# A two-layer gated cross-attention model on one core: maxima in a PSUM bank, and Pool no longer ordered around VectorE's subtraction

## The chip, the core and the metric

The kernel runs on one core of a Trainium2 chip, as one program for all five engines: TensorE (PE in the profile), VectorE (DVE), ScalarE (ACT), GpSimd (POOL) and SyncE (SP). Each engine has its own list of instructions and takes them in the order in which they are written. Engines wait for one another through counting semaphores. The metric is the time of one execution on the device, in microseconds (us). Lower is better.

## The reference, cut to what matters

The input is x, of shape 2 x 512 x 128. Four steps follow one another, and each is gated and added to x: a cross-attention over 77 context tokens, a quantised feed-forward, a second cross-attention with a mask, and a last layer (convolution, self-attention, mixture of experts). The change lies in the third step alone:

```python
x = x + jnp.tanh(g_xattn[1]) * _L1_xattn_ref(ctx_1024, _layernorm(x, axis=-1), mask_BxSxS2_fk1, ...)

def _L1_xattn_ref(key, query, mask, w_q, w_k, w_v, w_o):
    q = jnp.einsum('blj,njd->bnld', query, w_q)
    k = jnp.einsum('blj,njd->bnld', key, w_k)
    v = jnp.einsum('blj,njd->bnld', key, w_v)
    score = jnp.einsum('bnid,bnkd->bnik', q, k) / sqrt_d
    m = mask[:, None]
    score = score * m + NEG * (1.0 - m)
    attn = jax.nn.softmax(score, axis=-1)
    out = jnp.einsum('bnij,bnjk->bnik', attn, v)
    out = jnp.einsum('bnlj,njk->blk', out, w_o)
    return out
```

There are 16 heads and 77 keys, so a row of scores has 16 x 77 = 1232 numbers.

## The kernel before, in words

The 1024 rows of x are cut into T = 8 tiles of 128 rows. In the second cross-attention, `cross(1)` on each engine, tile number i is called u = 8 + i, since the semaphores count on from the first cross-attention. One tile goes through these steps:

1. TensorE, line L1000: the scores of all 16 heads into PSUM banks 0 to 2 (**scores**).
2. VectorE, L1389: scores times the mask, from PSUM into one of NP = 4 buffers of `Pb`, in SBUF (**mask product**). It counts up `cx_free`.
3. GpSimd, L513 (`masked`): adds `negm`, which is NEG where the mask is 0 (**mask sum**). For tile 0 VectorE does it itself, at L1472. It counts up `cx_add`.
4. VectorE, L1417: the negated maximum of each head into `mx` (**row maximum**).
5. VectorE, L1425 (`shift`): adds the negated maxima of 11 of the 16 heads to `Pb` in place (**subtraction**, 847 numbers). It counts up `cx_sub`. Both of its inputs, `Pb` and `mx`, lie in SBUF.
6. ScalarE, L692 and L695: the exponentials; its L692 does the other 5 heads from `Pb` and `mx` itself.
7. VectorE, L1432 and L1436: the sums of the rows and their reciprocals (**sums**, **reciprocal**). The last counts up `cx_rec`.
8. GpSimd, L484 (`norm`): multiplies by the reciprocals (**normalisation**).
9. TensorE, L1027: ten transposes into banks 3 to 5 (**turn**); ScalarE, L679, copies them to SBUF.
10. TensorE, L1040: ten accumulating products with the values into bank 6 or 7, by turns (**output**).
11. VectorE, L1443: adds the gated output to x (**residual**). It counts up `cx_res`.

The order of each engine's work is written out by hand. In lap k VectorE does: subtraction of tile k, mask product of tile k+2, row maximum of tile k+1, sums and reciprocal of tile k, residual of tile k-3. Lap 0 also holds a layernorm's last steps (L1356 to L1368) behind the subtraction, and lap 7 holds a layernorm (`ln(3, 0)`, L1344 to L1368) around its sums. GpSimd does mask sum of tile 1, and then for each tile k the normalisation of tile k-1 and the mask sum of tile k+2. TensorE does scores of tile i, turn of tile i-4, output of tile i-5; scores end with tile 7.

Two waits keep GpSimd and VectorE's subtraction apart. GpSimd waits for the subtraction of tile k before its two operations, and the subtraction waits until GpSimd is through with them:

```python
                if u < 2 * T:
                    pool.wait_ge(cx_sub, u + 1)
...
                    dve.wait_ge(cx_add, min(i + 2, T) if i else 1)
```

Behind the eighth tile the self-attention of the last layer begins. VectorE cuts q and k into parts (L1509, L1514), adds a bias to v (L1519), and then does the residuals of tiles 6 and 7 and a layernorm (`ln(3, 1)`). The parts go through DRAM and come back as `Qst` and `Kst` (queue `qk_stacks`). TensorE transposes the layernorm's result (L863), does two of three taps of a convolution (L960), and then the first products of the self-attention (L1114), whose maxima VectorE takes (L1672, and L1680 for a rounding of eight of them).

Of the kernel before, what the change touches and what calls it, by code (L numbers as in the profile page):

```python
# [24 lines left out]
def flamingo_gated_two_layers(nc, x, ctx_1024, mask, g_xattn, g_ffn, cross_w, ffn_w, conv_w, conv_b, wqkv, bqkv, wo,  # L25
                              bo, ln1_g, ln1_b, gate_w, gate_b, w1, b1, w2, b2, ln2_g, ln2_b, out):
    B, S, D = x.shape
    KEYS = ctx_1024.shape[1]
    P = 128
    T = B * S // P  # L30
# [6 lines left out]
    DVE_HEADS = HEADS - 5  # L37
# [29 lines left out]
    with ExitStack() as stack:  # L67
# [3 lines left out]
        def sem(name):  # L71
            return stack.enter_context(nc.semaphore(name))

        ps = stack.enter_context(nc.psum_tensor("ps", [P, 8, 512], F32))
# [4 lines left out]
        x_sb = sb("x_sb", [P, T, D])  # L79
# [35 lines left out]
        tg = sb("tg", [P, 4])  # L115
# [121 lines left out]
            sem("moe_" + n) for n in ("h", "relu", "scaled", "y", "sum", "turned"))  # L237
        o_done, stored = sem("o_done"), sem("stored")
        last_gate = sem("last_gate")
        x1_pool = sem("x1_pool")  # L240


# [11 lines left out]
        CBANK = [[0, 1, 2, 0, 1], [7, 4, 5, 7, 6]]  # L254

        def tr_bank(n, b):
            return CBANK[b][0] if n == 3 else {(0, 0): 2, (1, 1): 6, (2, 0): 3}.get((n, b), 7)


        JOBS = ([("ctx", 0, 0)] + [("Q", 0, i) for i in range(2)] + [("K", 0, i) for i in range(3)]  # L260
# [36 lines left out]
        def ev(i):  # L297

            return i + 1 - sum(j <= i for j in DVE_JOBS)

        def pairs_of(i):
            return range(3 * i, min(3 * i + 3, PAIRS))
# [155 lines left out]
        def _(pool):  # L458
# [54 lines left out]
                pool.tensor_tensor(pv, pv, negm[:, t, :].unsqueeze(1).to_broadcast([P, HEADS, KEYS]), ALU.add)\  # L513
                    .then_inc(cx_add, 1)


            masked(T + 1)
            for u in range(T, 2 * T + 1):
                if u < 2 * T:
                    pool.wait_ge(cx_sub, u + 1)  # L520
                if u > T:
                    norm(u - 1)
                if u + 2 < 2 * T:
                    masked(u + 2)
# [330 lines left out]
        def _(pe):  # L855
# [118 lines left out]
            def cross(l):  # L974
# [3 lines left out]
                for i in range(T + lag + 1):  # L978
# [54 lines left out]
                    if i > lag:  # L1033
                        j = i - lag - 1
                        u, b = l * T + j, j // TB
                        pe.wait_ge(cx_pte, u + 1)
                        if j >= 2:
                            pe.wait_ge(cx_res, u - 1)
                        for r in range(RT):
                            last = pe.matmul(ps[:, 6 + u % 2, 0:D], PT[:, u % 2, r * P:(r + 1) * P], VO[:, b, r, :],  # L1040
                                             start=(r == 0), stop=(r == RT - 1))
                        last.then_inc(cx_o, 1)
                        if l and i == T + lag - 1:
                            conv(0, 3)
# [294 lines left out]
        def _(dve):  # L1339
# [36 lines left out]
            def cross(l):  # L1376
# [17 lines left out]
                def shift_banks(i):  # L1394
# [10 lines left out]
                    if i >= NP:  # L1405
# [5 lines left out]
                    dve.tensor_tensor(dst[:, H0:HEADS], rest, m[:, H0:HEADS].unsqueeze(2)  # L1411
                                      .to_broadcast([P, HEADS - H0, KEYS]), ALU.subtract).then_inc(cx_sub, 1)

                def row_max(i):
                    u = T + i
                    dve.wait_ge(cx_add, i + 1)
                    dve.tensor_reduce(mx[:, u % 2, :], heads(Pb[:, u % NP, 0:HK]), AX.X, ALU.max, negate=True)\  # L1417
                       .then_inc(cx_max, 1)

                def shift(i):  # L1420
                    u = T + i
                    src = heads(Pb[:, u % NP, 0:HK])
                    dve.wait_ge(cx_max, u + 1)
                    dve.wait_ge(cx_add, min(i + 2, T) if i else 1)
                    dve.tensor_tensor(src[:, 0:DVE_HEADS], src[:, 0:DVE_HEADS], mx[:, u % 2, 0:DVE_HEADS].unsqueeze(2)  # L1425
                                      .to_broadcast([P, DVE_HEADS, KEYS]), ALU.add).then_inc(cx_sub, 1)

                def sums(i):
# [9 lines left out]
                def residual(i):  # L1438
                    u = l * T + i
                    if u == 0:  # L1440
                        dve.wait_ge(tg_done, 1)
                    dve.wait_ge(cx_o, u + 1)
                    dve.scalar_tensor_tensor(x_sb[:, i, :], ps[:, 6 + u % 2, 0:D], tg[:, l:l + 1], x_sb[:, i, :],  # L1443
                                             ALU.mult, ALU.add).then_inc(cx_res, 1)

                if l == 0:
# [410 lines left out]
```

## Time and profile before

| | |
|---|---|
| time, median of 3 runs | 457.96 us (457.01 to 462.29) |
| profiled execution, its own time | 459.18 us |
| its span, from the first to the last instruction | 457.4 us |
| mean granted clock of TensorE | 0.950 of full speed |
| busy: PE, DVE, ACT, POOL | 402.2, 303.3, 233.5, 91.8 us |

The second cross-attention runs from about 126 to 199 us of the span. A time behind an instruction is when it started, in us from the start of the span. In these views an engine's next instruction can start a little ahead of the printed end of the last one, so a lap is best read from start to start.

### The profile page before, as it was taken

What the parts mean: (1) busy time and instruction counts of PE and PEld (TensorE: products, weight loads), DVE (VectorE), ACT (ScalarE), POOL (GpSimd) and SP (SyncE); (2) the same over time, 40 slices, a digit from 0 to 9 for tenths busy, and PEclk for the clock granted to TensorE, in tenths of its full rate; (3) what the DMA queues carried; (4) which work ended last, traced back from release to release, by engine and by line L of the source; (5) the groups of instructions that cost most, each with busy time, mean ns of one, the idle gap of its engine ahead of it and who ended that gap; (6) DMA issues with size and microseconds to landing.
All of it is one profiled execution on the core that took longest, in us unless ns stands there. A gap on an engine that the chain in (4) does not pass through costs nothing.

```text
span 457.4 us, 5698 instructions
## 1 busy us (share of the span) xinstructions
PE 402.2 (88%) x2004; PEld 219.6 (48%) x2004; DVE 303.3 (66%) x557; ACT 233.5 (51%) x464; POOL 91.8 (20%) x65
## 2 busy tenths in 40 slices
PE   8999997947886886889899998799999999999994
PEld 8686896426754575683212222223234444343441
DVE  3788876599889889357888888771124643564344
ACT  3855455686344666421077777657824443424330
POOL 5028740000026776123600000040000000000000
PEclk9999999875999999999679999979989999999999
DMA  7945000000002300064423000000101111110200
GB/s 237 233 114 185 2 0 1 0 0 2 0 1 88 96 1 1 1 175 102 118 74 88 2 1 2 2 2 1 49 23 47 35 35 43 28 41 29 69 0 23
DMA packets 24449, 22.32 MB, mean 49 GB/s; under 512 B 9519, under 2 KB 18869, under 8 KB 24421
## 3 DMA queue, kind: packets, MB, share of 16 engines
q1 hardware_dynamic: 23592, 21.34, 16.9%
q0 software_dynamic: 160, 0.39, 0.3%
q8 instruction: 16, 0.26, 0.3%
q10 hardware_dynamic: 669, 0.23, 0.2%
q14 instruction: 12, 0.10, 0.1%
HBM read 18.12 MB, written 3.70 MB: 48 GB/s over the span
## 4 chain that ended last, share of the span: by engine, by line
PE 63%; DVE 18%; POOL 7%; ACT 5%; issue 3%; DMA 2%; SPq 0%; DVEq 0%; ACTq 0%; POOLq 0%
PE ps L1233 13%; PE ps L1244 12%; PE ps L1137 7%; PE ps L1125 5%; PE ps L1040 4%; POOL reg L513 3%; PE ps L993 3%; PE ps L1114 3%; POOL reg L484 2%; ACT reg L775 2%; DVE nm L1672 2%; PE ps L1027 2%; DVE reg L1425 2%; PE ps L921 2%; PE ps L1074 1%
## 5 line engine op out<-in xcount | busy, mean ns | idle before, releaser
L1672 DVE TENSOR_REDUCE nm<-ps 128x2 f32<-128x1024 f32 x64 | 75.9, 1219 | 17.5 <-PE ps L1114 17.0
L775 ACT ACTIVATE reg<-ps 128x512 f32<-128x512 f32 x128 | 69.1, 600 | 34.4 <-PE ps L1125 34.4
L1755 DVE TENSOR_TENSOR reg<-reg,ffnT 128x512 f32<-128x512 f32 x64 | 42.8, 690 | 49.7 <-ACT reg L819 35.5
L819 ACT ACTIVATE reg<-ps,cols 128x512 f32<-128x512 f32 x64 | 43.6, 687 | 60.9 <-PE ps L1233 60.9
L1233 PE MATMUL ps<-xT,wreg 128*128 128x512 f32 x128 | 61.7, 608 | 0.0
L1244 PE MATMUL ps<-reg,wreg 128*128 128x512 f32 x128 | 59.5, 608 | 0.0
L1125 PE MATMUL ps<-prep,Kst 50*128 50x512 bf16 x128 | 40.9, 410 | 3.8 <-ACT reg L775 3.8
L484 POOL TENSOR_TENSOR reg<-reg,sr 128x1232 f32<-128x1232 f32 x16 | 35.9, 2249 | 22.4 <-DVE sr L1436 13.6
L1244 PEld LDWEIGHTS ps<-reg,wreg 128*128 128x128 f32 x128 | 24.3, 194 | 29.8 <-issue 28.3
L1040 PE MATMUL ps<-vreg,reg 128*128 128x128 f32 x320 | 38.3, 275 | 0.0
L1040 PEld LDWEIGHTS ps<-vreg,reg 128*128 128x128 f32 x320 | 37.0, 192 | 0.7 <-issue 0.7
L1137 PE MATMUL ps<-reg,prep 128*9 128x512 f32 x256 | 35.5, 627 | 1.9 <-ACT OT L784 1.0
L1233 PEld LDWEIGHTS ps<-xT,wreg 128*128 128x128 f32 x128 | 21.2, 189 | 31.9 <-ACT reg L819 18.6
L1114 PE MATMUL ps<-Kst,prep 48*128 48x512 bf16 x128 | 29.1, 426 | 2.3 <-DVE nm L1672 1.9
L679 ACT ACTIVATE reg<-ps 128x1280 f32<-128x1280 f32 x16 | 19.7, 1230 | 18.5 <-PE ps L1027 18.5
L1125 PEld LDWEIGHTS ps<-prep,Kst 50*128 50x128 bf16 x128 | 10.0, 96 | 32.3 <-ACT reg L775 25.9
L1027 PE MATMUL ps<-ident,reg 128*128 128x128 f32 x160 | 20.2, 273 | 5.6 <-POOL reg L484 3.8
L1114 PEld LDWEIGHTS ps<-Kst,prep 48*128 48x128 bf16 x128 | 6.7, 97 | 35.6 <-issue 18.5
L1000 PE MATMUL ps<-areg,xT 128*128 128x512 f32 (+1 forms) x48 | 18.4, 519 | 5.7 <-DVE reg L1389 4.9
L1027 PEld LDWEIGHTS ps<-ident,reg 128*128 128x128 f32 x160 | 18.1, 141 | 7.8 <-POOL reg L484 4.1
L513 POOL TENSOR_TENSOR reg<-reg,negm 128x1232 f32<-128x1232 f32 x7 | 18.7, 2677 | 14.8 <-DVE reg L1389 14.8
L695 ACT ACTIVATE reg<-reg 128x1232 f32<-128x1232 f32 (+1 forms) x16 | 17.1, 1069 | 8.4 <-DVE reg L1425 7.9
(204 smaller groups left out, 577.0 us busy)
## 6 DMA issues: line engine op xcount, KB each, us to landing
ffnT<-probs_d SPq DMA_DIRECT2D x16, 256.0 KB, 3.1
wreg<-in_L_ffn_w SPq DMA_DIRECT2D x1, 2048.0 KB, 10.5
qk_stacks<-reg SPq DMA_DIRECT2D x8, 192.0 KB, 2.9
prep<-qk_stacks SPq DMA_DIRECT2D x6, 192.0 KB, 3.7
Kst<-qk_stacks SPq DMA_DIRECT2D x6, 192.0 KB, 4.7
wreg<-in_L_xattn_w_q SPq DMA_DIRECT2D x2, 512.0 KB, 6.6
wreg<-in_L_xattn_w_k SPq DMA_DIRECT2D x2, 512.0 KB, 7.9
wreg<-in_L_xattn_w_v SPq DMA_DIRECT2D x2, 512.0 KB, 8.0
```

Source lines behind the costliest of these rows:

```text
L484: pool.tensor_tensor(pv, pv, sr[:, r, :].unsqueeze(2).to_broadcast([P, HEADS, KEYS]), ALU.mult)\
L775: act.activation(Eb[:, n % NE, :], ps[:, e_bank("scores", n), :], ACT.Exp, scale=SH ** -0.5)\
L819: act.activation(hT[:, y % 2, c, :], ps[:, 2 + n % 2, :], ACT.Relu, bias=cols[:, y % E * EC + c:y % E * EC + c + 1]).then_inc(m_relu, 1)
L1027: last = pe.transpose(tbank[:, r * P:(r + 1) * P], Pb[:, u % NP, r * P:(r + 1) * P], ident[:])
L1040: last = pe.matmul(ps[:, 6 + u % 2, 0:D], PT[:, u % 2, r * P:(r + 1) * P], VO[:, b, r, :], start=(r == 0), stop=(r == RT - 1))
L1114: mm = pe.matmul(ps[:, bank + h, :], Qst[rows, b, 2 * quad + p, t * P:(t + 1) * P], Kst[rows, b, 2 * quad + p, :], start=True, stop=True)
L1125: pe.matmul(ps[:, bank, :], Kst[rows, b, 2 * quad + j // 2, t * P:(t + 1) * P], Qst[rows, b, 2 * quad + j // 2, :], start=True, stop=True) ...
L1137: last = pe.matmul(ps[32 * j:32 * j + SH + 1, 6, :], Vaug[:, b * TB + t, 4 * quad + j, :], Eb[:, (4 * g + j) % NE, :], start=(t == 0), sto ...
L1233: pe.matmul(ps[:, 2 + n % 2, :], w1_sb[:, y % E, c * P:(c + 1) * P], xT[:, y // E * S:(y // E + 1) * S], start=True, stop=True).then_inc(m ...
L1244: mm = pe.matmul(bank, w2_sb[:, e * EC + c, :], hT[:, y % 2, c, :], start=False, stop=(e == E - 1 and c == EC - 1))
L1672: dve.tensor_reduce(nm[:, it % 2, 2 * p:2 * p + 2, t], ps[:, bank:bank + 2, :], AX.X, ALU.max, negate=True).then_inc(a_max, 1)
L1755: dve.tensor_tensor(hT[:, y % 2, c, :], hT[:, y % 2, c, :], pbc[:, y % PB], ALU.mult).then_inc(m_scaled, 1)
```

## The change

The negated maxima of 11 heads are copied by VectorE from `mx` into PSUM bank 7, and the subtraction reads them from there, behind a semaphore of their own (`cx_banked`). The subtraction no longer waits for GpSimd's next mask sum, and GpSimd no longer waits for the subtraction. Since bank 7 is taken, every output of the second cross-attention goes to bank 6, so that the output of tile j waits for the residual of tile j-1, where it waited for that of tile j-2. One transpose of a layernorm's result moves from bank 7 to bank 6.

```diff
         def tr_bank(n, b):
-            return CBANK[b][0] if n == 3 else {(0, 0): 2, (1, 1): 6, (2, 0): 3}.get((n, b), 7)
+            return CBANK[b][0] if n == 3 else {(0, 0): 2, (1, 1): 6, (2, 0): 3, (2, 1): 6}.get((n, b), 7)
...
+        def out_bank(u):
+
+            return 6 if u >= T else 6 + u % 2
...
             masked(T + 1)
             for u in range(T, 2 * T + 1):
-                if u < 2 * T:
-                    pool.wait_ge(cx_sub, u + 1)
                 if u > T:
                     norm(u - 1)
...
                         pe.wait_ge(cx_pte, u + 1)
-                        if j >= 2:
+                        if l and j:
+                            pe.wait_ge(cx_res, u)
+                        elif j >= 2:
                             pe.wait_ge(cx_res, u - 1)
                         for r in range(RT):
-                            last = pe.matmul(ps[:, 6 + u % 2, 0:D], PT[:, u % 2, r * P:(r + 1) * P], VO[:, b, r, :],
+                            last = pe.matmul(ps[:, out_bank(u), 0:D], PT[:, u % 2, r * P:(r + 1) * P], VO[:, b, r, :],
                                              start=(r == 0), stop=(r == RT - 1))
...
+                banked = ps[:, 7, 0:DVE_HEADS]
...
                     dve.wait_ge(cx_max, u + 1)
-                    dve.wait_ge(cx_add, min(i + 2, T) if i else 1)
-                    dve.tensor_tensor(src[:, 0:DVE_HEADS], src[:, 0:DVE_HEADS], mx[:, u % 2, 0:DVE_HEADS].unsqueeze(2)
+                    dve.tensor_copy(banked, mx[:, u % 2, 0:DVE_HEADS]).then_inc(cx_banked, 1)
+                    dve.wait_ge(cx_banked, i + 1)
+                    dve.tensor_tensor(src[:, 0:DVE_HEADS], src[:, 0:DVE_HEADS], banked.unsqueeze(2)
                                       .to_broadcast([P, DVE_HEADS, KEYS]), ALU.add).then_inc(cx_sub, 1)
...
-                    dve.scalar_tensor_tensor(x_sb[:, i, :], ps[:, 6 + u % 2, 0:D], tg[:, l:l + 1], x_sb[:, i, :],
+                    dve.scalar_tensor_tensor(x_sb[:, i, :], ps[:, out_bank(u), 0:D], tg[:, l:l + 1], x_sb[:, i, :],
                                              ALU.mult, ALU.add).then_inc(cx_res, 1)
```

The added lines move the numbers of lines behind them: the subtraction L1425 becomes L1434, the copy is L1432, the row maximum L1417 becomes L1425, the mask product L1389 becomes L1393, the sums L1432 become L1441, the reciprocal L1436 L1445, the residual L1443 L1452; GpSimd's mask sum L513 becomes L518 and its normalisation L484 L489.

VectorE's list before, from the reciprocal of lap 3 to the row maximum of lap 4 (a tensor left of the arrow is written, those right of it are read; in brackets the semaphores that the row waits for, as in the names above; `reg` holds `Pb`, `ps` is PSUM):

```order
L1436 RECIPROCAL sr<-sm 128x16 [waits cx_norm,cx_sum]
L1443 SCALAR_TENSOR_TENSOR x_sb<-ps,tg,x_sb 128x128 [waits cx_out]
L1425 TENSOR_TENSOR reg<-reg,mx 128x847 [waits cx_masked,cx_max]
L1389 TENSOR_TENSOR reg<-ps,mask_sb 128x1232 [waits cx_turned,cx_scores]
L1417 TENSOR_REDUCE mx<-reg 128x16 [waits cx_masked]
```

And the same place after:

```order
L1445 RECIPROCAL sr<-sm 128x16 [waits cx_norm,cx_sum]
L1452 SCALAR_TENSOR_TENSOR x_sb<-ps,tg,x_sb 128x128 [waits cx_out]
L1432 COPY ps<-mx 128x11 [waits cx_max]
L1434 TENSOR_TENSOR reg<-reg,ps 128x847 [waits cx_maxima_in_bank]
L1393 TENSOR_TENSOR reg<-ps,mask_sb 128x1232 [waits cx_turned,cx_scores]
L1425 TENSOR_REDUCE mx<-reg 128x16 [waits cx_masked]
```

The subtraction has one row more ahead of it and no longer waits for `cx_masked`, which GpSimd counts up. GpSimd's list before, from its first mask sum:

```order
L513 TENSOR_TENSOR reg<-reg,negm 128x1232 [waits cx_free,negm_done]
L513 TENSOR_TENSOR reg<-reg,negm 128x1232 [waits cx_free,cx_shifted]
L484 TENSOR_TENSOR reg<-reg,sr 128x1232 [waits cx_rec,cx_shifted]
L513 TENSOR_TENSOR reg<-reg,negm 128x1232 [waits cx_free]
L484 TENSOR_TENSOR reg<-reg,sr 128x1232 [waits cx_rec,cx_shifted]
```

And after:

```order
L518 TENSOR_TENSOR reg<-reg,negm 128x1232 [waits cx_free,negm_done]
L518 TENSOR_TENSOR reg<-reg,negm 128x1232 [waits cx_free]
L489 TENSOR_TENSOR reg<-reg,sr 128x1232 [waits cx_rec]
L518 TENSOR_TENSOR reg<-reg,negm 128x1232 [waits cx_free]
L489 TENSOR_TENSOR reg<-reg,sr 128x1232 [waits cx_rec]
```

The order of GpSimd's operations is the same. A normalisation now waits only for the reciprocals that it reads, and a mask sum only for the mask product.

## Rows read from the trace of the kernel before

**Rows 1.** Chain of waits, second cross-attention: start us, us, engine, tile, line.
```profile
149.72 1.05 DVE reg L1425
...
155.73 1.05 DVE reg L1425
...
156.85 2.25 POOL reg L484
159.10 2.56 POOL reg L513
...
173.79 1.04 DVE reg L1425
```

**Rows 2.** VectorE in order of time, lap 3: start us, us, instruction [idle before, releaser].
```profile
155.73 1.04 DVE L1425 TENSOR_TENSOR reg<-reg,mx 128x847 f32<-128x847 f32 x1 [1.05 <-POOL reg L513]
156.69 1.43 DVE L1389 TENSOR_TENSOR reg<-ps,mask_sb 128x1232 f32<-128x1232 f32 x1
158.04 1.42 DVE L1417 TENSOR_REDUCE mx<-reg 128x16 f32<-128x1232 f32 x1
159.38 1.02 DVE L1432 TENSOR_REDUCE sm<-reg 128x11 f32<-128x847 f32 x1
160.44 0.25 DVE L1436 RECIPROCAL sr<-sm 128x16 f32<-128x16 f32 x1
160.61 0.26 DVE L1443 SCALAR_TENSOR_TENSOR x_sb<-ps,tg,x_sb 128x128 f32<-128x128 f32 x1
```

**Rows 3.** TensorE in order of time, the scores of two laps.
```profile
158.27 2.31 PE L1000 MATMUL ps<-areg,xT 128*128 128x512 f32 x6 [0.38 <-DVE reg L1389]
...
164.29 1.10 PE L1000 MATMUL ps<-areg,xT 128*128 128x512 f32 x2 [0.39 <-DVE reg L1389]
```

**Rows 4.** VectorE and GpSimd in order of time, where both work in SBUF at once.
```profile
134.74 3.23 POOL L513 TENSOR_TENSOR reg<-reg,negm 128x1232 f32<-128x1232 f32 x1 [11.78 <-DVE reg L1389]
135.44 2.54 DVE L1356 TENSOR_TENSOR lnt<-lnt 128x4 f32<-128x4 f32 x1
...
178.45 0.86 DVE L1344 BATCH_NORM_STATS2 st<-x_sb 128x6 f32<-128x128 f32 x4
178.61 2.25 POOL L484 TENSOR_TENSOR reg<-reg,sr 128x1232 f32<-128x1232 f32 x1 [1.45 <-DVE reg L1425]
179.76 1.12 DVE L1349 SCALAR_TENSOR_TENSOR lnt<-mv 128x4 f32<-128x4 f32 x1
```

**Rows 5.** Single lines over the whole span: duration in ns, min/median/max.
```profile
L513 POOL TENSOR_TENSOR reg<-reg,negm x7: 2578/2585/3226, 134.7 to 171.1; 128x1232 f32<-128x1232 f32 x7
L1349 DVE SCALAR_TENSOR_TENSOR lnt<-mv x10: 161/162/1119, 5.6 to 353.4; 128x4 f32<-128x4 f32 x10
L1389 DVE TENSOR_TENSOR reg<-ps,mask_sb x8: 1431/1434/1442, 128.8 to 168.7; 128x1232 f32<-128x1232 f32 x8
L1472 DVE TENSOR_TENSOR reg<-reg,negm x1: 1443/1443/1443, 130.3 to 130.3; 128x1232 f32<-128x1232 f32 x1
```

**Rows 6.** TensorE and VectorE in order of time, the end of the stage.
```profile
196.92 2.40 PE L1040 MATMUL ps<-vreg,reg 128*128 128x128 f32 x20
...
197.82 0.34 DVE L1443 SCALAR_TENSOR_TENSOR x_sb<-ps,tg,x_sb 128x128 f32<-128x128 f32 x1
...
205.19 1.99 PE L960 MATMUL ps<-xTp,convT 128*128 128x512 f32 x4 [0.69 <-ACT xTp L590]
...
207.53 0.39 PE L1114 MATMUL ps<-Kst,prep 48*128 48x512 bf16 x2 [0.35 <-DMA Kst<-qk_stacks]
```

**Rows 7.** GpSimd and VectorE in order of time, self-attention's first maxima.
```profile
217.53 2.12 POOL L545 TENSOR_TENSOR raw<-raw,reg 128x1024 f32<-128x1024 f32 x1
217.55 2.13 DVE L1680 CAST Mst<-nm 128x16 bf16<-128x16 f32 x1
...
226.81 1.23 DVE L1672 TENSOR_REDUCE nm<-ps 128x2 f32<-128x1024 f32 x1 [0.47 <-PE ps L1114]
```

**Rows 8.** One stretch: us, each engine's busy us, granted clock, DMA share, GB/s.
```profile
223.00:227.00 4.00, 4.00 (x11) 1.52 (x10) 2.93 (x4) 0.00 (x0) 1.62 (x1) 0.50 0.85 236
```

More of the change, by code:

```diff
@@ L239, in flamingo_gated_two_layers @@
         last_gate = sem("last_gate")
+        cx_banked = sem("cx_maxima_in_bank")
         x1_pool = sem("x1_pool")
```

## The prediction

> **What bounds the kernel now.** I read the chain of waits first, for the stretch of the change, then each engine's list in order of time, then single lines. The chain in the second cross-attention is the same four steps over and over [rows 1]: the subtraction on VectorE, GpSimd's normalisation (2.25 us), GpSimd's mask sum (2.56 us), the next subtraction. The reader is to see a ring between two engines in which nothing overlaps: 1.05 + 2.25 + 2.56 and the gaps between them make the 6.01 us from 149.72 to 155.73. Four such laps, 149.72 to 173.79, take 24.07 us. VectorE is not full in them: it stood idle 1.05 us ahead of the subtraction of lap 3 [rows 2], until GpSimd was done. TensorE waits too, 0.38 us a lap, for VectorE [rows 3]: its own work is 164.29 - 158.27 - 0.39 = 5.63 us a lap.
>
> Why two engines were kept apart is seen where they are not [rows 4, 5]. GpSimd's first mask sum began while a subtraction ran and took 3.23 us; its median is 2.585. The next VectorE instruction, of four numbers, has two inputs in SBUF; it took 2.54 us, until GpSimd was through (134.74 + 3.23 = 137.97; 135.44 + 2.54 = 137.98). L1349, 0.16 us elsewhere, took 1.12 and ended with GpSimd's normalisation. So a VectorE instruction with two SBUF inputs and a GpSimd operation exclude each other, and whoever is second stands still. The mask product has one input in PSUM: it starts at 156.69, GpSimd's normalisation at 156.85 [rows 1, 2], neither is lengthened, and all eight mask products lie between 1.431 and 1.442 us.
>
> **The change, part by part.**
>
> *The subtraction reads PSUM.* It then has one SBUF input, as the mask product has. No row shows this very form (the SBUF operand comes first here, second there), so I bound it: 1.04 us as now, or held for a whole GpSimd operation, which is the second rival. The nearest row, the mask product, is not held, and I take that. As for the price of a PSUM operand, the mask product took 1.434 us and the same size with both inputs in SBUF 1.443 [rows 5]: nothing. The Trainium skill (VectorE: DVE Perf Modes, "The TRN2 errata") has a rule that speaks against it: its table gives PSUM-source instructions 62 cycles more of fixed cost than SBUF-source ones at 0.96 GHz. By that, as an estimate, each subtraction would cost 0.06 us more, some 0.4 us in all, and the time would be 454.6; rows 5 do not show it.
>
> *The copy of 11 maxima* is new, eight times. No row shows it. The nearest are 0.16 us for four numbers [rows 5] and 0.25 us for 16 reciprocals [rows 2], and a dependent instruction starts 0.04 us behind the end of the last (159.38 + 1.02 to 160.44). So it takes a slot of 0.20 to 0.29 us; a plain copy is nearer the first, and I take 0.20.
>
> *The waits between the subtraction and GpSimd go.* VectorE's lap is then its own work, start to start [rows 2]: subtraction 0.96, mask product 1.35, row maximum 1.34, sums 1.06, reciprocal 0.17, residual about 0.17 (as behind the reciprocal), copy 0.20: 5.25 us. What is late next? GpSimd needs 2.25 + 2.58 = 4.83 us a lap and is not. Its mask sum of tile k+3 starts when VectorE's mask product is through, in lap k+1, and is read by the row maximum in lap k+2, some 2.6 us after it ends. TensorE needs 5.63 us, which is more than 5.25, but only for three laps (scores of tiles 5, 6, 7 with turn and output beside them). At the first of them its scores are ready about 1.05 us before VectorE wants them; 0.38 us a lap is lost, and 0.29 us is left at the third. So it is VectorE's lap that counts. The first of the four laps has no residual (0.17 us less): 4 x 5.25 - 0.17 = 20.83 against 24.07, a gain of **3.24**.
>
> *Ahead of these laps* the first mask sum is no longer held by a subtraction: 2.58 for 3.23 us, and the held instruction of rows 4, on whose layernorm the next scores hang, is free **0.65** earlier. It is still held, by the mask sum itself.
>
> *Behind them* one more copy comes ahead of the last subtraction: **-0.20**. L1349 was held for 0.96 us by the normalisation of tile 6. That one now starts at its reciprocal, not behind the last subtraction, and ends about 2.58 us after the reciprocal began (0.25 + 0.08 + 2.25). L1349 comes 0.17 + 0.17 + 0.20 + 0.96 + 1.31 = 2.81 us after it (the last from 178.45 to 179.76 [rows 4]). So it is free by 0.23 us: **+0.96**. Up to here 0.65 + 3.24 - 0.20 + 0.96 = **4.65**, at the layernorm that leads to the convolution and the parts of q and k.
>
> *One output bank.* The output of tile j now waits for the residual of tile j-1. Inside the laps that residual is done before TensorE is through with scores and turn; a wait of some tenths without consequence stands at the first output without scores. At the end it bites [rows 6]: the last output started at 196.92, but the residual of tile 6, which stands behind the cut of q and k and the bias of v on VectorE, ended at 197.82 + 0.34 = 198.16. Queued behind the output on TensorE are the transposes of the last layernorm and the convolution; VectorE's last residual and that layernorm wait too. All of it comes 198.20 - 196.92 = 1.28 us later, against the rest. The self-attention's first products waited 0.35 us for a DMA after the convolution's two taps (205.19 + 1.99 = 207.18, then 207.53). That cover is used up, and the rest, **-0.93**, is lost: these products then wait for TensorE's own taps, not for the DMA.
>
> Sum: 4.65 - 0.93 = **3.72 us**. From 207.53 on each step starts from the one before it (products, maxima, products), and I carry the whole amount to the end. Against the profiled execution's 459.18 that gives 455.5; it lies 1.2 us above the median of the three runs, 457.96, so on that footing **454.2**. With copies of 0.29 us it is 0.7 us less gain, 454.9. A change of 2%, 9.2 us, is about what a measurement of this kernel can tell from none; this one is 0.8%.
>
> **The rivals.**
>
> *A hold further on falls away (faster).* In the self-attention's beginning VectorE's rounding L1680 started 0.02 us after a GpSimd subtraction and was held 2.13 us [rows 7]. Both lists hang on the same products, so their distance stays nearly as it is, and 0.02 us decides who is second. If the rounding is first, about 1.96 us are won. Right behind it TensorE's granted clock is 0.50, the lower level of 1.2 GHz [rows 8]; ahead of the drop it had stood idle waiting for that rounding. In the slow stretch VectorE waits 0.47 us for each pair of products; with four of these saved, 1.9 us more. Time: 450.3 to 452.2. For it: the margin is tiny. Against: nothing moves the two against each other by design, and the three timed runs may hold both outcomes already.
>
> *The subtraction still excludes GpSimd (slower).* Then the change doesn't do what it says. The normalisation starts about 0.31 us after the reciprocal begins, the subtraction wants to start at 0.54 and stands until 0.31 + 2.25 = 2.56. A lap becomes 5.25 + 2.02 = 7.27 us against 6.01, 5.0 us lost in four laps; the 0.96 of L1349 may stay, and with the copies and the output bank, some 4 to 6 us are lost: 462 to 464. It decides from the point where the printed subtraction is longer than about 1.8 us, since a lap has 0.76 to lose. Against it: eight mask products, none held. For it: operands in the other order are not shown. The Trainium skill (SBUF — State Buffer, "Who interferes with whom") says that an instruction with at most one SBUF input, outside the two-port modes, does not contend; by that rule, this rival falls.
>
> *The gain is won in the stage and lost behind it (no change).* The self-attention is fed by DMAs through DRAM and by the two engines' first laps; if a transfer or a clock drop that sits elsewhere sets its start, the time is 456 to 459. For it: 0.93 of 4.65 us is already lost there by my own sum. Against: those transfers are issued by engines that are themselves earlier.
>
> **How the numbers follow.** My forecast, a gain of 2.5 to 4.7 us (453.3 to 455.5, or up to 456 where the copy is dear), 0.64; the fallen hold 0.14; no change 0.14; the subtraction still excluded 0.06; something else 0.02. The predicted time is the forecast's, 454.2. The range runs to 450.3 less half a us for the spread of the runs on the fast side, and over most of the no-change case on the other: 449.8 to 458.6. It leaves out the excluded subtraction, and ends of the others. Faster by over 2% (below 448.8) needs the fallen hold and more than its price: 0.04. Slower by over 2% (above 467.1) needs more than the second rival gives: 0.02. Within 2%: 0.94.
>
> **What would show it.** Right: the printed subtraction is 1.04 us beside running GpSimd operations; laps of about 5.25 us; copies of 0.16 to 0.25; L1349's counterpart 0.16; the convolution's transposes 4.65 us earlier; the last output waiting 1.28 us for a residual; the first self-attention products 3.7 us earlier, released by TensorE's taps. Wrong: subtractions of 2 us or more; laps above 5.6, set by TensorE; the first products waiting for the DMA as before.

## The result and the profile after

| | before | changed |
|---|---|---|
| median of 22 runs each, us | 457.5 (452.7 to 462.29) | 455.5 (448.29 to 456.13) |
| mean of these 22 | 457.15 | 453.33 |
| ratio, 95% interval | | 0.9849 [0.982, 0.9877] |
| profiled execution, us (span) | 459.18 (457.4) | 456.13 (454.3) |

By the ratio, the changed kernel is faster by 1.5%, about 6.9 us; I had forecast 0.8%, 3.72 us. The ratio is made from the fast runs of each kernel: of the changed kernel, whose times lie near 449.5 and near 455.7 us, these are almost only the first, of the kernel before nearly all. The plain means differ by 3.82 us. So the 6.9 us are partly a matter of which executions stand side by side, and the size is read below from stages of profiles, and from several executions of each kernel.

The profiled execution after, in the stage. First the chain of waits (start us, us, engine, tile, line):

```profile
148.71 0.93 DVE reg L1434
...
153.80 0.93 DVE reg L1434
...
159.07 1.04 DVE reg L1434
...
164.47 1.04 DVE reg L1434
...
169.87 1.04 DVE reg L1434
```

Between these rows no piece is GpSimd's any more; in [rows 1] the normalisation and the mask sum stood between every two subtractions. The laps are 5.09, 5.27, 5.40 and 5.40 us, 21.16 together, where before they were 24.07. VectorE's and GpSimd's lists in one lap, answering to [rows 2]:

```profile
158.70 0.26 DVE L1452 SCALAR_TENSOR_TENSOR x_sb<-ps,tg,x_sb 128x128 f32<-128x128 f32 x1
158.87 2.25 POOL L489 TENSOR_TENSOR reg<-reg,sr 128x1232 f32<-128x1232 f32 x1
158.88 0.16 DVE L1432 COPY ps<-mx 128x11 f32<-128x11 f32 x1
159.07 1.04 DVE L1434 TENSOR_TENSOR reg<-reg,ps 128x847 f32<-128x847 f32 x1
160.17 1.44 DVE L1393 TENSOR_TENSOR reg<-ps,mask_sb 128x1232 f32<-128x1232 f32 x1
161.53 1.43 DVE L1425 TENSOR_REDUCE mx<-reg 128x16 f32<-128x1232 f32 x1
161.69 2.58 POOL L518 TENSOR_TENSOR reg<-reg,negm 128x1232 f32<-128x1232 f32 x1 [0.57 <-DVE reg L1393]
162.87 1.02 DVE L1441 TENSOR_REDUCE sm<-reg 128x11 f32<-128x847 f32 x1
163.93 0.25 DVE L1445 RECIPROCAL sr<-sm 128x16 f32<-128x16 f32 x1
```

The subtraction runs from 159.07 to 160.11, wholly within the normalisation (158.87 to 161.12), and neither is lengthened: 1.04 and 2.25 us, as apart. All eight copies and subtractions, and the operations that were held before (single lines: duration in ns, min/median/max):

```profile
L1432 DVE COPY ps<-mx x8: 157/162/163, 134.2 to 173.6; 128x11 f32<-128x11 f32 x8
L1434 DVE TENSOR_TENSOR reg<-reg,ps x8: 1036/1036/1037, 134.4 to 173.8; 128x847 f32<-128x847 f32 x8
L518 POOL TENSOR_TENSOR reg<-reg,negm x7: 2580/2587/2597, 134.5 to 167.1; 128x1232 f32<-128x1232 f32 x7
L1353 DVE SCALAR_TENSOR_TENSOR lnt<-mv x10: 161/162/165, 5.6 to 350.4; 128x4 f32<-128x4 f32 x10
```

The longest mask sum fell from 3226 to 2597 ns, the longest of the layernorm's first step (L1349 before, L1353 now) from 1119 to 165 [rows 5]. A four-number step further on in that layernorm, L1364 (L1360 before), still takes 2.10 us in both profiles and ends with GpSimd's normalisation (177.68 + 2.10 = 179.78 after, 177.51 + 2.26 = 179.77); it lies on the way to the transposes at 180.99. TensorE in one lap, then the end of the stage with VectorE, answering to [rows 3, 6]:

```profile
156.74 2.23 PE L1002 MATMUL ps<-areg,xT 128*128 128x512 f32 x6
158.81 1.25 PE L1029 MATMUL ps<-ident,reg 128*128 128x128 f32 x10
159.90 2.40 PE L1044 MATMUL ps<-vreg,reg 128*128 128x128 f32 x20
162.13 2.23 PE L1002 MATMUL ps<-areg,xT 128*128 128x512 f32 x6
...
180.99 0.66 PE L865 MATMUL ps<-ident,xn 128*128 128x128 f32 x4 [1.77 <-DVE xn L1372]
...
193.14 0.34 DVE L1452 SCALAR_TENSOR_TENSOR x_sb<-ps,tg,x_sb 128x128 f32<-128x128 f32 x1
193.63 2.47 PE L1044 MATMUL ps<-vreg,reg 128*128 128x128 f32 x20 [1.23 <-DVE x_sb L1452]
...
201.97 1.98 PE L962 MATMUL ps<-xTp,convT 128*128 128x512 f32 x4 [0.69 <-ACT xTp L592]
...
203.88 0.39 PE L1118 MATMUL ps<-Kst,prep 48*128 48x512 bf16 x2
```

TensorE no longer waits for VectorE in this lap: scores to scores is 5.39 us, its own work, and it is now TensorE that sets the lap. At the end, the last output waits 1.23 us for the residual of tile 6, and the self-attention's first products start right behind the taps (201.97 + 1.98 = 203.95; ends are modelled), not behind a DMA. And the self-attention's first maxima, answering to [rows 7]:

```profile
213.89 2.12 POOL L547 TENSOR_TENSOR raw<-raw,reg 128x1024 f32<-128x1024 f32 x1
213.91 2.13 DVE L1689 CAST Mst<-nm 128x16 bf16<-128x16 f32 x1
```

The rounding is held as before, by the same 0.02 us.

**The span in three parts.** I cut each profile at the first mask product of this cross-attention and at the self-attention's first products: ahead, the stage, the tail (us). The last column is where, inside the stage, TensorE's granted clock stood at 0.50, its lower level of 1.2 GHz.

| profile | ahead | stage | tail | span | lower level in the stage |
|---|---|---|---|---|---|
| before, first | 128.77 | 78.76 | 249.87 | 457.4 | none |
| before, second | 126.38 | 80.62 | 248.70 | 455.7 | 183.4 to 186.8 |
| before, third | 127.08 | 80.62 | 248.70 | 456.4 | 184.0 to 187.4 |
| changed, first | 128.52 | 75.36 | 250.42 | 454.3 | none |
| changed, second | 128.01 | 75.36 | 250.43 | 453.8 | none |
| changed, third | 126.61 | 75.36 | 245.83 | 447.8 | none |
| changed, fourth | 126.44 | 75.35 | 249.00 | 450.8 | none |

The stage of the changed kernel is the same in four executions to 0.01 us. Against the one execution of before from which I predicted it is 78.76 - 75.36 = 3.40 us shorter. Against the other two it is 5.26 us shorter: there the clock falls near the end of the laps, and the stage takes 80.62 - 78.76 = 1.86 us more. In the second, 1.65 of them are there when the convolution's taps start (204.45 - 126.38 = 78.07 against 205.19 - 128.77 = 76.42), and 0.21 are a longer wait for the DMA behind the taps (0.56 for 0.35). The spread of the changed kernel's times doesn't come from the stage: between its second and third profile 1.40 us lie ahead of it and 4.60 in the tail. Ahead, the long one has a fall of the clock of 3.4 us that the short one doesn't have (a granted clock of 0.57 from 79 to 83, against 1.00). The tail of the first and of the third profile, behind the held rounding (one row is a stretch: us, busy us of PE, PEld, DVE, ACT and POOL, granted clock, DMA share, GB/s), of the first

```profile
223.00:227.00 4.00, 3.72 (x15) 1.29 (x15) 3.65 (x5) 2.15 (x5) 0.00 (x0) 0.50 0.61 173
...
235.00:239.00 4.00, 4.00 (x20) 0.57 (x17) 2.27 (x3) 2.06 (x4) 0.00 (x0) 0.50 0.99 233
239.00:243.00 4.00, 3.64 (x22) 0.76 (x18) 3.49 (x4) 3.21 (x7) 0.00 (x0) 0.88 0.40 98
```

and of the third:

```profile
220.00:224.00 4.00, 4.00 (x14) 1.14 (x12) 3.35 (x5) 1.05 (x3) 0.00 (x0) 0.50 0.76 221
...
228.00:232.00 4.00, 3.83 (x24) 0.81 (x21) 3.14 (x3) 2.76 (x7) 0.00 (x0) 0.95 0.03 8
```

The same fall lasts from 216.1 to 240.0 in the one (23.9 us) and from 214.7 to 228.4 in the other (13.7 us). Every profile of either kernel has this fall. It isn't all of the tail's spread: in the fourth profile it is the shortest, 216.9 to 227.2 (10.2 us), and the tail is 3.17 us longer than the third's all the same. There the clock falls twice more, 6.8 us from 292.0 and 3.4 us from 329.6, where the third profile stays at 1.00:

```profile
294.00:295.00 1.00, 1.00 (x4) 0.10 (x1) 1.00 (x2) 1.00 (x3) 0.92 (x2) 0.50 0.00 0
...
331.00:332.00 1.00, 1.00 (x2) 0.38 (x2) 0.00 (x0) 0.00 (x0) 0.00 (x0) 0.50 0.00 0
```

All time at the lower level in the tail together, from the windows, is 18.1 us in the third profile, 22.2 in the fourth and 30.0 in the first two, and their tails are 245.83, 249.00 and 250.4 us.

### The profile page after: what moved, and what is told of

It is laid out like the page before. It is cut to its first block, busy times and chain, and to the rows that moved or that the text cites. A ratio compares the mean times of both kernels' runs of the same rounds, so it can differ in the third digit from the quotient of the medians.

```text
span 454.3 us, 5691 instructions
## 1 busy us (share of the span) xinstructions
PE 402.5 (89%) x2004; PEld 218.8 (48%) x2004; DVE 302.5 (67%) x565; ACT 233.7 (51%) x464; POOL 91.3 (20%) x65
## 4 chain that ended last, share of the span: by engine, by line
PE 67%; DVE 23%; ACT 5%; issue 3%; POOL 1%; DVEq 0%; ACTq 0%; POOLq 0%
PE ps L1237 13%; PE ps L1248 12%; PE ps L1141 7%; PE ps L1044 6%; PE ps L1129 5%; PE ps L1118 3%; PE ps L995 3%; PE ps L923 2%; ACT reg L777 2%; DVE mx L1425 2%; DVE nm L1681 2%; PE ps L1029 2%; DVE reg L1393 2%; DVE sm L1441 2%; PE ps L1078 1%
## 5 line engine op out<-in xcount | busy, mean ns | idle before, releaser
L1248 PE MATMUL ps<-reg,wreg 128*128 128x512 f32 x128 | 57.8, 594 | 0.0
L1129 PE MATMUL ps<-prep,Kst 50*128 50x512 bf16 x128 | 41.9, 422 | 3.5 <-ACT reg L777 3.5
L489 POOL TENSOR_TENSOR reg<-reg,sr 128x1232 f32<-128x1232 f32 x16 | 35.9, 2249 | 16.0 <-DVE sr L1445 16.0
L1141 PE MATMUL ps<-reg,prep 128*9 128x512 f32 x256 | 36.8, 649 | 1.9 <-ACT OT L786 1.0
L518 POOL TENSOR_TENSOR reg<-reg,negm 128x1232 f32<-128x1232 f32 x7 | 18.1, 2587 | 17.7 <-DVE reg L1393 17.7
L1029 PEld LDWEIGHTS ps<-ident,reg 128*128 128x128 f32 x160 | 18.1, 141 | 4.2 <-issue 3.1
```

The lines of the kernel that those rows point to most:

```text
L489: pool.tensor_tensor(pv, pv, sr[:, r, :].unsqueeze(2).to_broadcast([P, HEADS, KEYS]), ALU.mult)\
L1029: last = pe.transpose(tbank[:, r * P:(r + 1) * P], Pb[:, u % NP, r * P:(r + 1) * P], ident[:])
L1129: pe.matmul(ps[:, bank, :], Kst[rows, b, 2 * quad + j // 2, t * P:(t + 1) * P], Qst[rows, b, 2 * quad + j // 2, :], start=True, stop=True) ...
L1141: last = pe.matmul(ps[32 * j:32 * j + SH + 1, 6, :], Vaug[:, b * TB + t, 4 * quad + j, :], Eb[:, (4 * g + j) % NE, :], start=(t == 0), sto ...
L1248: mm = pe.matmul(bank, w2_sb[:, e * EC + c, :], hT[:, y % 2, c, :], start=False, stop=(e == E - 1 and c == EC - 1))
```

## The experiments

My theory at first: the stage gains what the work says, some 3.4 us in every execution; the rest of the time between the kernels is the clock behind the first maxima, which the held rounding sets off. The rival: the stage itself has gained more, or the hold is a coin that the changed kernel wins. The first eight runs went by that; when the stage of before proved to have two lengths, the last ones asked for the ring of waits and its clock.

**The ring kept** (the change, with both waits back).

```
 for u in range(T, 2 * T + 1):
+    if u < 2 * T:
+        pool.wait_ge(cx_sub, u + 1)
...
 dve.wait_ge(cx_banked, i + 1)
+dve.wait_ge(cx_add, min(i + 2, T) if i else 1)
```

> The changed kernel with both waits put back, so that the maxima come from PSUM and the outputs share a bank, but GpSimd and the subtraction are ordered as before. If the gain is the ring's opening, laps are 6.0 us again, the copy lies in VectorE's idle time, and the stage is about 79 us (78.8 before, 0.65 less for the first mask sum, 1.0 more for the output bank): 1 us slower than before at most. Rival: reading from PSUM is a gain by itself; then the stage is nearer 75.4.

Median 457.03 of 10, ratio to before 1.0002 [0.9969, 1.0035]. VectorE:

```profile
159.41 0.16 DVE L1434 COPY ps<-mx 128x11 f32<-128x11 f32 x1
...
160.38 1.04 DVE L1437 TENSOR_TENSOR reg<-reg,ps 128x847 f32<-128x847 f32 x1 [0.81 <-POOL reg L518]
...
166.40 1.04 DVE L1437 TENSOR_TENSOR reg<-reg,ps 128x847 f32<-128x847 f32 x1 [0.81 <-POOL reg L518]
```

The lap is 6.02 us again, and the copy lies in the idle time. So the PSUM operand, the copy and the output bank together leave the time where it was; without the ring's opening there is no gain. The stage took 81.16 us, where 79 had been expected, with 6.8 us at the lower clock in it (181.6 to 188.4).

**The maxima read from SBUF** (the change, without the copy and its wait; the ring stays open).

```
-dve.tensor_copy(banked, mx[:, u % 2, 0:DVE_HEADS]).then_inc(cx_banked, 1)
-dve.wait_ge(cx_banked, i + 1)
-... banked.unsqueeze(2) ...
+... mx[:, u % 2, 0:DVE_HEADS].unsqueeze(2) ...
```

> The changed kernel without the copy: the subtraction reads the maxima from SBUF, with GpSimd still not ordered around it. If two SBUF inputs exclude a GpSimd operation, the subtraction is held for the normalisation in each lap, 2 to 3 us in place of 1.04, laps are about 7.3 us in place of 5.4 and the time is 6 to 9 us above the changed kernel. Rival: the order of the waits was the whole cost and the place of the maxima none; then it is the changed kernel's time or 1.6 us less, for the eight copies.

Median 456.73 of 10, ratio 0.9995 [0.9958, 1.0032]. VectorE and GpSimd:

```profile
158.40 2.59 POOL L518 TENSOR_TENSOR reg<-reg,negm 128x1232 f32<-128x1232 f32 x1
160.34 1.54 DVE L1432 TENSOR_TENSOR reg<-reg,mx 128x847 f32<-128x847 f32 x1
160.94 3.05 POOL L489 TENSOR_TENSOR reg<-reg,sr 128x1232 f32<-128x1232 f32 x1
```

The two exclude each other, but not as I had priced it. The subtraction is ready ahead of the normalisation (160.34 against 160.94), waits only for the rest of the running mask sum (until 160.99), and it is the normalisation that then waits (3.05 for 2.25 us). The lap is 5.55 us, not 7.3: dearer than the change's 5.40, far cheaper than the ring. The stage is nonetheless 79.06, 3.70 more than with the change. Up to the subtraction at 149.70, 22.27 us from the first mask product, 2.08 us more are spent than there: the layernorm's held instruction takes 2.54 for 1.70, and the clock stood at 0.50 from 139.6 to 143.0, behind which a mask product waits 2.67 us for its scores. The laps cost 0.58 more, and the layernorm's first step is held again, 0.90 for 0.16. These come to 3.40 of the 3.70 us, holds and a clock fall that the changed kernel doesn't have. So with the open ring alone these ten runs show no gain either: it takes both, the opened waits and the maxima in PSUM.

**The last output in the other bank** (the change, but the last output has bank 7 and waits for one residual less).

```
-return 6 if u >= T else 6 + u % 2
+return (7 if u == 2 * T - 1 else 6) if u >= T else 6 + u % 2
...
-pe.wait_ge(cx_res, u)
+pe.wait_ge(cx_res, u - (j == T - 1))
```

> The changed kernel, with only the output of the last tile in bank 7, so that it waits for the residual of tile 5 and not of tile 6. If the one bank costs what the prediction said, the last output starts 1.28 us earlier and the self-attention's first products 0.93 us earlier, released by the DMA again. Rival: the transposes and the convolution's taps set that start by another way, and nothing moves.

Median 450.91 of 4, ratio 0.9865 [0.9814, 0.9917]. The stage is 74.38, 0.98 shorter; TensorE:

```profile
201.00 0.39 PE L1118 MATMUL ps<-Kst,prep 48*128 48x512 bf16 x2 [0.42 <-DMA Kst<-qk_stacks]
```

The cover is back: the products wait for the DMA, as in [rows 6]. So the output bank's term, -0.93 in the prediction, is shown by its undoing. In four runs the total can't tell 1 us.

**The changed kernel again**, unchanged, on another chip, to see whether its stage is as long in a short execution as in a long one.

> The changed kernel once more, unaltered, for the profile of an execution of the other group, beside the same runs of the kernel before. First theory: the two groups (449.5 and 455.7 us) are one clock drop after the first eight maxima that lasts about 13 us in one and about 23 us in the other, as 23.4 us in the profile of a slow one; the stage of the change itself has the same length in both, 75.4 us from the first mask product to the first self-attention products. Second theory: the groups differ in the second cross-attention, and that stretch is 3 us shorter in the fast one.

448.3 to 455.62 in 6 runs, median 449.75, ratio 0.9839 [0.9796, 0.9882]. The profiled execution was the long one, 455.62, and its stage 75.36 all the same: the second row of the changed kernel in the table.

**Single profiles of both kernels**, two of each, unchanged.

> The kernel before, unaltered, for a second profile of it. First theory (the clock drop after the first eight maxima begins with the same idle stretch in both kernels and differs only in length from run to run): a drop of 13 to 24 us that begins within 1 us of the held rounding's end, a stage of 78.8 us from the first mask product to the first self-attention products, 455 to 458 us. Second theory (the change altered how long the drop lasts): again 13 to 14 us here.

> The changed kernel, unaltered, for a profile of an execution near 449.5 us. First theory: the stage is 75.4 us long as in the slow ones, and the drop after the first eight maxima is some 10 us shorter than their 23.4 and 24 us. Second theory: the stage itself differs.

> The kernel before, unaltered, a third profile. If the ring's idle stretches make the clock fall, more often than not TensorE's granted clock is 0.50 for 3 to 7 us between 180 and 190 us, and the stage is 79.9 to 81.2 us; without a fall it is 78.8.

> The changed kernel, unaltered, a fourth profile. No fall of the clock between 126 and 200 us, a stage of 75.4 us, and one of the two times, 449.5 or 455.7.

457.5 and 449.67 on one chip, 458.21 and 452.57 on another: the lower rows of the table. Two expectations missed: the second profile of before has a stage of 80.62, not 78.8, and the last of the changed kernel is neither near 449.5 nor near 455.7. TensorE in the second profile of before, the last laps:

```profile
168.82 1.31 PE L1027 MATMUL ps<-ident,reg 128*128 128x128 f32 x10 [1.28 <-POOL reg L484]
...
174.85 1.31 PE L1027 MATMUL ps<-ident,reg 128*128 128x128 f32 x10 [2.49 <-POOL reg L484]
...
180.26 1.28 PE L1027 MATMUL ps<-ident,reg 128*128 128x128 f32 x10 [1.87 <-ACT reg L679]
...
183.31 1.10 PE L863 MATMUL ps<-ident,xn 128*128 128x128 f32 x4 [1.76 <-DVE xn L1368]
```

and its windows:

```profile
177.00:180.00 3.00, 1.40 (x13) 1.20 (x11) 2.86 (x9) 1.53 (x4) 1.67 (x2) 1.00 0.00 0
180.00:183.00 3.00, 1.28 (x10) 1.07 (x10) 2.96 (x5) 1.35 (x2) 2.35 (x2) 1.00 0.00 0
183.00:186.00 3.00, 2.69 (x13) 2.69 (x14) 0.51 (x2) 0.60 (x1) 0.00 (x0) 0.56 0.03 5
```

TensorE, which in the ring has no scores left to do in the last laps, stands idle 1.28, 2.49, 1.87 and 1.76 us ahead of its next four groups, and behind that the clock falls. In the changed kernel (third profile) the corresponding windows keep it:

```profile
173.00:176.00 3.00, 1.71 (x16) 1.53 (x15) 2.82 (x14) 2.36 (x4) 1.30 (x2) 1.00 0.00 0
176.00:179.00 3.00, 1.28 (x10) 1.07 (x10) 2.96 (x6) 1.24 (x1) 2.11 (x2) 1.00 0.00 0
179.00:182.00 3.00, 2.93 (x25) 2.92 (x26) 0.28 (x3) 0.60 (x1) 0.00 (x0) 1.00 0.02 5
```

In the first profile of the changed kernel its idle times there were 0.90, 0.75, 1.31 and 1.77 us.

**Products in the ring's gaps** (the kernel before, with 27 idle products of TensorE, two matmuls of 128 x 128 each, onto a scratch bank, put into these four gaps).

```
+if l and i in (T, T + 1, T + 2):
+    pe.wait_ge(cx_free, T)
+    idle_products((5, 9, 7)[i - T], bank=2)
 pe.wait_ge(cx_nrm, u + 1)
...
 if l and i == T + lag - 2:
+    idle_products(6, bank=2)
     conv(0, 0)
```

> The kernel before, with 27 dummy products of TensorE in the four places where it stands idle 1.3 to 2.5 us in the ring's last laps (ahead of the turns of tiles 4, 5 and 6 and of the last layernorm's transposes). If that idleness makes the clock fall inside the stage, no fall is seen between 126 and 200 us, the stage is 78.8 us in each profile, and the time is 1 to 2 us less than the kernel before in the mean, with the laps still 6.0 us. If not, falls of 3 to 7 us remain there and the mean is the same.

Median 454.49 of 12, where before had 457.52 (17 runs on the same chip); ratio 0.9951 [0.9915, 0.9987], which is 2.2 us less, with bounds of 0.6 and 3.9. The windows:

```profile
179.00:182.00 3.00, 3.00 (x29) 2.98 (x27) 2.87 (x9) 1.53 (x4) 1.71 (x1) 1.00 0.00 0
182.00:185.00 3.00, 2.70 (x24) 2.46 (x22) 2.91 (x5) 1.53 (x2) 2.52 (x2) 1.00 0.00 0
185.00:188.00 3.00, 2.57 (x23) 2.48 (x23) 0.73 (x3) 0.63 (x2) 0.00 (x0) 1.00 0.00 0
```

The stage has no fall and takes 78.31 us: up to the convolution's taps it is as long as in the first profile of before (205.03 - 128.63 = 76.40 against 76.42), and behind them the products didn't wait for the DMA. The added products do no work of the kernel and shorten no lap; they fill the gaps alone. This fits the gaps as what brings the clock down there, and a cost near 1.86 us. It isn't proof by itself: it is one profile, one of the three of before has no fall either, and the total also holds the tail's spread.

**The rounding ahead of GpSimd's subtraction**, in the changed kernel and, the same two lines, in the kernel before.

```
+if n:
+    pool.wait_ge(a_cut, 2)
```

> The changed kernel, with one wait more: GpSimd's second subtraction of the q and k parts waits until VectorE's first rounding of maxima is through, so that the rounding can't be held. The changed kernel's runs fell into two groups, about 449.5 and 455.7 us. First theory: the second group is the hold of 2.1 us and the clock drop behind it; then every run here is near 449.5 and the granted clock stays at 1.00 in the stretch that follows the first eight maxima. Second theory: the clock drops there by itself, whoever is held; then two groups remain, each earlier by at most 2 us.

> The kernel before, with the same one wait of GpSimd. First theory (hold and clock drop make the two groups): all runs near 453, and the first experiment is 3.7 us faster than this one, as the sum of the prediction said. Second theory: runs spread from 452 to 458 as before, at most 2 us earlier.

In the changed kernel: median 450.79 of 4, mean 450.54, ratio 0.9858 [0.9802, 0.9914]. VectorE and GpSimd:

```profile
212.26 0.18 DVE L1691 CAST Mst<-nm 128x16 bf16<-128x16 f32 x1
...
212.79 2.12 POOL L549 TENSOR_TENSOR raw<-raw,reg 128x1024 f32<-128x1024 f32 x1 [0.64 <-DVE Mst L1693]
```

The hold is gone at a cost of 0.64 us to GpSimd, and the fall begins later, at 221.5, but it doesn't go away: it lasts to 235.2. In the kernel before: median 455.47 of 7, mean 454.90 against 456.53 on that chip, ratio 0.9962 [0.9922, 1.0002], undecided; its stage, 79.90, had the fall of the ring at 184.7 to 188.2. So no gain is clear of the noise in either kernel, and the tail's fall comes without the hold too.

**Products in the hold** (the change, with two more idle fillers of TensorE ahead of the turn of the first maxima and one behind).

> The changed kernel with three more dummy products of TensorE at the place where it stands idle behind the held rounding. If that idleness is what begins the clock drop, the drop starts some 10 us later, at the next gap, or not at all, though the rounding is still held for 2.1 us; the time is 2 to 4 us less in the middle of the runs. If the drop begins for another reason, it begins at the same place and the two groups stay at 449.5 and 455.7.

Median 452.3 of 6 (448.4 to 455.14), ratio 0.9861 [0.9807, 0.9914]. The rounding is held 2.13 us as always. In the profile the fall begins at 225.0, behind a later gap of TensorE of 1.78 us, where the changed kernel's four begin between 214.7 and 216.9, and it is 6.8 us long. That is as the first theory had it, in one profile; but the times scatter as before, and the total is undecided.

**The bank and the rounding together** (the change, with both edits above), and **the same without the next gap** (a sum with v and the clearing of a bank one step earlier, and two more idle fillers).

> The last output in bank 7 and the rounding of maxima ahead of GpSimd's second subtraction, both at once. If both terms stand by themselves: 0.98 us less up to the first self-attention products and 3.3 us less up to the first step of exponentials, in which there is no hold; the time is about 448.5, with no run above 453. Rival: what the hold gives back is lost again in a clock drop that begins later; then 450 to 451, as in the first experiment.

> Experiment six, and the bias of v and the zeroing of a bank, 1.2 us of VectorE work that leave TensorE idle 1.8 us at the first step of exponentials, one step earlier, with two dummy products of TensorE beside them. If the two gaps are what begins the clock drop of 10 to 23 us, the clock stays at 1.00 there, and the time is 445 to 447 with less spread. If not, it is that of experiment six.

Median 448.46 of 6 (446.94 to 450.29), ratio 0.9807 [0.9767, 0.9848], stage 73.99; and 448.45 of 6 (444.46 to 450.29), ratio 0.9803 [0.9756, 0.9851]. On the same chip the changed kernel had a median of 449.75; a lead of 1.3 us over it isn't clear of the spread of six runs each, while that over the kernel before is. The fall in the tail is still there in the second, 222.8 to 229.7, so the gaps that I filled are not all of its cause. It is 6.8 us long in these two profiles and in that of the products in the hold, and 10.2 to 23.9 us in all the others.

## Why the prediction missed in size

Point by point, by its own steps:

- **The subtraction reads PSUM and isn't held**: 1.036 to 1.037 us, eight of eight. The second rival falls, by its condition; and its price was wrong too (a lap of 7.27; the run with the maxima in SBUF shows 5.55), because I let the subtraction come behind the normalisation, while it is ready ahead of it and goes first. The Trainium skill's rule (SBUF — State Buffer, "Who interferes with whom") of the single SBUF input holds here, now with the SBUF operand first. The higher fixed cost that the Trainium skill (VectorE: DVE Perf Modes, "The TRN2 errata") gives PSUM sources isn't seen: 1.036 us with one operand in PSUM, 1.03 to 1.04 before with both in SBUF.
- **The copy**: 0.16 us and a slot of 0.19, against 0.20.
- **The first mask sum**: 0.64 us shorter, against 0.65.
- **The laps**: 2.91 us gained, against 3.24. The first two are as worked out (5.09 and 5.27); the last two are 5.40, not 5.25. I had looked at the scores alone to see whether TensorE is late. But the mask product also waits for the turn of the tile whose buffer it takes, and that ends at 158.81 + 1.25 = 160.06, just ahead of the mask product at 160.17. In both laps it starts 0.11 us behind the end of the turn (the second: 164.20 + 1.25 = 165.45, then 165.56). So TensorE's 5.39 us set them (I had read 5.63 for its own work, and still taken VectorE's lap as the one that counts).
- **L1349's hold**: gone, +0.96 as worked out. Up to the convolution's transposes 56.91 - 52.47 = 4.44 us were gained (185.68 - 128.77 before, 180.99 - 128.52 after), against 4.65.
- **The output bank**: the last output waits 1.23 us (1.28 foretold), the DMA's cover is used up, and 4.44 - 3.40 = 1.04 is lost, against 0.93.
- **The stage**: 3.40 against 3.72.
- **The fallen hold**, the first rival: the 0.02 us is no coin. The rounding is held 2.13 or 2.14 us in all twelve profiles in which nothing was done about it.
- **The gain lost behind the stage**, the last rival: no DMA takes it back, but the tail of the changed kernel's first two profiles is 0.6 to 1.7 us longer than the tails of before, so part of it is lost there in these executions, and in the third profile the tail is shorter than in any of before.

**The step that failed** is the last of the sum: that 3.72 us are carried whole to the end, made against one profiled execution. Where I wrote that each step from 207.53 on starts from the one before it, I took TensorE's clock as given, ahead of that point and behind it. In the execution that I read it happened not to fall in the stage. In both other profiles of the kernel before it does, also when the rounding is put first there, and with the ring kept under the new operand; in none of the nine profiles with the ring open and the maxima in PSUM (the changed kernel's four, and those of five experiments) does it. The term that is missing is thus +1.86 us, in the executions that have the fall: the open ring spares it. With it the stage gives 3.40 + 1.86 = 5.26 us. That it is TensorE's idle time in the last laps which brings the clock down is supported by the run that filled the gaps alone (no fall in its profile, 2.2 us less), not shown beyond doubt. I had seen the gaps in TensorE's list and the lower clock in [rows 8], and not asked whether the ring's own gaps could bring it down. That the plain means differ by 3.82 us, near my 3.72, is luck as far as the sum goes: behind the stage the tails of the changed kernel alone differ by 4.60 us.

What is left of 6.9 us lies outside the stage. Part of it is which executions are compared. Among the executions of both whose mean granted clock is known, six of before at 0.961 took 452.08 to 453.09 us and seven of the changed kernel at the same clock 449.48 to 450.26; their means are 2.9 us apart, near the stage's 3.40. But most of before lie at 0.949 to 0.954, and six of the changed kernel at 0.965, where none of before does. So of the 6.9 us some 3 are left at an equal clock, and the rest goes with the clock that the executions had. In the tail the fall behind the first maxima lasts 6.8 to 23.9 us in the profiles, and 10.2, 13.7 or 23.9 in executions of the changed kernel. A tail of about 246 us comes with the ring kept (246.07) as with the ring open (245.83), so it isn't the opening by itself that gives it. What sets the length of the falls in the tail stays open: neither the hold, nor the gaps that I filled, are all of it.

## What to carry to other kernels

Where two engines exclude each other in SBUF and were put into a ring for it, one small operand in PSUM can open the ring, as here; neither the operand without the opened waits nor the opened waits without the operand gained anything. Then look which third engine sets the next lap, and through every buffer, not only through the data. A gap of an engine that isn't the bound may still cost time, if it is TensorE's and its clock falls behind it, 1.86 us in this stage; and whether it falls should be read from more than one profile before a sum is made against one.

## What the hardware showed that I had not expected

Instructions of VectorE and GpSimd with two inputs each in SBUF took turns: VectorE's, ready at 160.34, waited only for the GpSimd instruction that was running and went ahead of the next, which took 3.05 for 2.25 us. A lap took 5.55 us with it, where I had priced 7.27. The granted clock of TensorE fell for 3.4 us, and 6.8 in one run, in the midst of a stage in which it was used every few us, behind gaps of 1.3 to 2.5 us; with 27 products in these gaps it stayed at 1.00 in the one profile taken. And it need not fall: the same ring kept the full clock in the first profile of before, with gaps of 1.27, 2.48, 1.86 and 1.77 us, and lost it in the second, with 1.28, 2.49, 1.87 and 1.76.
